# Criss-cross attention over 16 images: fp16 parts of a scaled image, a ring of value tiles, and the row apply behind the values

**Profiler page.** How to read it: one execution, slowest core, us unless ns; L and a number is a source line. 1 busy time by engine, 2 the same in 40 slices (tenths; PEclk the granted TensorE clock), 3 DMA queues, 4 the chain that set the end, 5 groups by cost and what they waited for, 6 DMA issues and landing times.

```text
span 3522.2 us, 68081 instructions
## 1 busy us (share of the span) xinstructions
PE 3091.6 (88%) x24064; PEld 2656.4 (75%) x24064; DVE 2554.9 (73%) x2776; ACT 1953.7 (55%) x3347; POOL 1409.2 (40%) x871
## 2 busy tenths in 40 slices
PE   6989879898798988989889797997979979799895
PEld 5777767777687777877778777786777867777775
DVE  6587685876859767597775867769677695776857
ACT  4646546465474655646556564564636656366462
POOL 4434344343443433443344433444324444254441
PEclk9999999999999999999999999999999999999998
DMA  4383663836539375392744927458384573836636
GB/s 147 87 247 119 160 203 87 259 110 169 191 93 278 91 188 176 101 290 71 202 162 113 277 72 207 154 136 248 78 222 138 145 233 84 247 114 162 210 89 199
DMA packets 514383, 577.70 MB, mean 164 GB/s; under 512 B 37344, under 2 KB 431072, under 8 KB 514016
## 3 DMA queue, kind: packets, MB, share of 16 engines
q1 hardware_dynamic: 493536, 539.36, 53.2%
q10 hardware_dynamic: 20480, 33.57, 3.5%
HBM read 270.80 MB, written 268.44 MB: 153 GB/s over the span
## 4 chain that ended last, share of the span: by engine, by line
PE 63%; DVE 11%; issue 9%; DMA 7%; ACT 4%; POOL 3%; ACTq 2%; SPq 1%; DVEq 0%; POOLq 0%
PE ps L420 14%; PE ps L422 14%; PE ps L421 14%; DVE xs L774 6%; DMA v_ring<-v_dram 6%; PE ps L474 6%; PE ps L475 5%; PE ps L523 3%; PE ps L525 3%; PE ps L524 3%; POOL split_lo L318 2%; ACTq L552 1%; DVE more_lo L318 1%; ACT split_hi L545 1%; DVE split_lo L318 1%
## 5 line engine op out<-in xcount | busy, mean ns | idle before, releaser
L318 POOL TENSOR_TENSOR split_lo<-xs,split_hi 128x1024 fp32r<-128x1024 f32 x288 | 750.2, 2605 | 1396.9 <-ACT split_hi L545 1388.7
L774 DVE SCALAR_TENSOR_TENSOR xs<-ps,out_mul,xs 128x512 f32<-128x512 f32 x1024 | 974.4, 1040 | 97.2 <-PE ps L525 97.2
L720 DVE SCALAR_TENSOR_TENSOR v_rows<-ps,v_mul,v_rows 128x512 f16<-128x512 f32 x512 | 375.2, 748 | 680.6 <-ACT v_rows L604 676.7
L420 PE MATMUL ps<-wv_hi,split_hi 128*128 128x512 f32 x2048 | 812.9, 397 | 10.3 <-POOL split_lo L318 9.8
L422 PE MATMUL ps<-wv_hi,split_lo 128*128 128x512 f32 x2048 | 814.8, 398 | 0.0
L421 PE MATMUL ps<-wv_lo,split_hi 128*128 128x512 f32 x2048 | 810.8, 396 | 0.0
L545 ACT ACTIVATE split_hi<-xs 128x1024 fp32r<-128x1024 f32 x368 | 385.7, 1052 | 387.9 <-PE ps L422 295.1
L604 ACT ACTIVATE v_rows<-ps,v_mul 128x512 f16<-128x512 f32 x512 | 346.5, 683 | 411.8 <-PE ps L422 410.6
L523 PE MATMUL ps<-pt,v_ring 128*128 128x128 f16 x2048 | 384.6, 229 | 201.1 <-DMA v_ring<-v_dram 184.0
L420 PEld LDWEIGHTS ps<-wv_hi,split_hi 128*128 128x128 f32 x2048 | 387.4, 189 | 107.6 <-DVE v_rows L720 17.6
L421 PEld LDWEIGHTS ps<-wv_lo,split_hi 128*128 128x128 f32 x2048 | 387.1, 189 | 94.6
(11 more groups left out here) (90 smaller groups left out, 5943.0 us busy)
## 6 DMA issues: line engine op xcount, KB each, us to landing
xs<-x_dram SPq DMA_DIRECT2D x256, 512.0 KB, 8.8
v_dram<-v_rows SPq DMA_DIRECT2D x1024, 128.0 KB, 2.4
v_ring<-v_dram SPq DMA_DIRECT2D x512, 256.0 KB, 6.6
out_dram<-xs SPq DMA_DIRECT2D x256, 512.0 KB, 6.7
k_high<-k_high ACTq DMA_DIRECT2D x128, 128.0 KB, 4.1
k_low<-k_low ACTq DMA_DIRECT2D x128, 128.0 KB, 4.2
wv_t_sb<-wv_t_dram SPq DMA_DIRECT2D x1, 1024.0 KB, 6.7
wv_sb<-wv_dram SPq DMA_DIRECT2D x1, 1024.0 KB, 9.5
```

The lines of the kernel that those rows point to most:

```text
L318: eng.tensor_tensor(by_row(slot("lo", s)), x_tiles(m, rows_of(s)), by_row(slot("hi", s)).bitcast(F32), ALU.subtract).then_inc(lo_split_poo ...
L420: pe.matmul(dst, lh, rh, start=(c == 0), stop=False)
L720: dve.scalar_tensor_tensor(out=v_tile(m, t)[:, :, P:2 * P], in0=v_bank(t), scalar=v_mul[:, 0:1], in1=v_tile(m, t)[:, :, 0:P], op0=ALU.mult ...
L774: dve.scalar_tensor_tensor(out=place, in0=sums, scalar=out_mul[:, 0:1], in1=place, op0=ALU.mult, op1=ALU.add).then_inc(added, 1)
```

**Starting point.**

| | before |
|---|---|
| time, median of 3 | 3526.51 us (3521.89 to 3536.63) |
| profiled execution | 3524.0 us, span 3522.2 us |
| PE busy | 3091.6 us (88%) |
| VectorE (DVE) busy | 2554.9 us (73%) |
| ScalarE (ACT) busy | 1953.7 us (55%) |
| GpSimd (POOL) busy | 1409.2 us (40%) |
| DMA | 577.70 MB, mean 164 GB/s |
| chain of waits, by engine | PE 63%, DVE 11%, issue 9%, DMA 7%, ACT 4%, POOL 3% |

**Computes.**

```python
# x: (16, 512, 64, 64) float32; Wq, Wk: (64, 512); Wv: (512, 512); biases; gamma
q = einsum('bchw,oc->bohw', x, Wq) + bq
k = einsum('bchw,oc->bohw', x, Wk) + bk
v = einsum('bchw,oc->bohw', x, Wv) + bv
e_h = einsum('bchw,bcgw->bhwg', q, k)      # keys of the same column
e_h = where(eye(64)[:, None, :], -1e30, e_h)   # without the pixel itself
e_w = einsum('bchw,bchu->bhwu', q, k)      # keys of the same row
att = softmax(concatenate([e_h, e_w], 3), 3)
out_h = einsum('bcgw,bhwg->bchw', v, att[..., :64])
out_w = einsum('bchu,bhwu->bchw', v, att[..., 64:])
return gamma[0] * (out_h + out_w) + x
```

**Modification.** The whole image is first scaled by a power of two, taken from its largest magnitude, and its splits, the weights' parts, the queries and the keys are fp16. GpSimd scales the next image in place (8 units), VectorE takes its maxima among the value tiles, and ScalarE scales it back where it adds the bias. The values go to a ring of 16 tiles instead of a whole-image buffer, so both images stay in SBUF, and the next one is loaded while the values are computed; row tiles are applied 14 tiles behind the values; column tiles are read back into the same ring. Row scores stand between the units of queries and keys; column scores are taken column by column. Queries and keys go through a float32 copy (qk_whole) and VectorE makes all of their parts, with the copies of the keys to the other partitions that DMA made before.

```diff
-    RING = 4
+    RING = 16
+    LEAD = 14
+    TURN_AT = (LEAD - 4, LEAD + 4, LEAD + 12)
+    DVE_LO = (5, 8, 11, 14)
+    AMAX_AT = (10, 11, 13, 15, 17, 19, 21, 23)
+    FACTORS_AT = 24
+    ROW_BANKS = (0, 1, 2)
+    COL_BANKS = (0, 4, 6)
...
-        split_lo = sb("split_lo", [P, 2, 2, CH, P], F32R)
+        split_hi = sb("split_hi", [P, SLOTS, 2, CH, P], F16)
+        split_lo = sb("split_lo", [P, SLOTS, 2, CH, P], F16)
+        v_ring = sb("v_ring", [P, RING, CH, 2 * P], F16)
...
             def image(b, m, following):      # SyncE
+                sp.wait_ge(stored, b * 64 + 64)
                 for t in range(HALF):
+                    if t % 2 == 0 and t // 2 < UNITS:
+                        u = t // 2
+                        if following:
+                            load(b + 1, 1 - m, u)
...
                     sp.wait_ge(v_hi, b * HALF + t + 1)
                     sp.wait_ge(v_lo, b * HALF + t + 1)
...
+                    sp.dma_start(v_rows_dram(t), v_ring[:, t % RING].rearrange("p c n -> p (c n)")).then_inc(
+                        v_stored[t % RING], 16)
+                for n in range(HALF // 2):
+                    sp.wait_ge(out_mm, b * TILES + HALF - RING + 2 * n + 2)
...
+                    place = 2 * n % RING
+                    sp.dma_start(v_ring[:, place:place + 2].rearrange("p t c n -> p (t c n)"),
+                                 v_cols_dram(n)).then_inc(col_loaded[place // 2], 16)
...
             def scores(b, n):                # TensorE
...
+                        for keys in (k_high, k_low):
+                            for a in range(2):
+                                queries, moving = (col_pixels(part, t + HALF * a) for part in (q_parts, keys))
+                                dst = ps[64 * a:64 * a + 64, bank, place + 64 * a:place + 64 * a + 64]
+                                last = pe.matmul(dst, queries, moving, start=keys is k_high, stop=keys is k_low)
...
             def image(b, m):
+                for u in range(UNITS):
+                    queries_keys(b, u)
+                    if u >= 3 and u % 2 == 1:
+                        scores(b, (u - 3) // 2)
+                values(b, 0)
+                scores(b, 3)
+                values(b, 1)
+                for n in range(4, S_GROUPS):
+                    scores(b, n)
+                for t in range(2, HALF):
...
+                    values(b, t)
...
+                    if t in TURN_AT:
+                        transposes(b, TURN_AT.index(t))
+                    if t >= LEAD:
+                        apply(b, t - LEAD)
+                for i in range(HALF - LEAD, TILES):
...
+                    apply(b, i)
...
             def image(b, m):                 # VectorE, queries and keys
+                    dve.wait_ge(qk_out, b * UNITS + u + 1)
+                    whole = qk_whole[:, u % 2]
+                    dve.tensor_copy(unit(q_parts[0:64], u), whole[0:64])
+                    dve.tensor_copy(unit(k_high[64:128], u), whole[64:128]).then_inc(qk_hi, 1)
+                    dve.wait_ge(qk_hi, b * 2 * UNITS + 2 * u + 1)
+                    dve.tensor_tensor(unit(q_parts[64:128], u), whole[0:64], unit(q_parts[0:64], u), ALU.subtract)
+                    dve.tensor_tensor(unit(k_low[64:128], u), whole[64:128], unit(k_high[64:128], u),
+                                      ALU.subtract).then_inc(qk_hi, 1)
+                    dve.tensor_copy(unit(k_high[0:64], u), unit(k_high[64:128], u))
+                    dve.wait_ge(qk_hi, b * 2 * UNITS + 2 * u + 2)
+                    dve.tensor_copy(unit(k_low[0:64], u), unit(k_low[64:128], u)).then_inc(qk_ready, 1)
...
+                    if t in AMAX_AT:
+                        amax_of_unit(b + 1, 1 - m, AMAX_AT.index(t))
+                    if t == FACTORS_AT:
+                        image_factors(b + 1, 1 - m)
+                    if t >= LEAD:
+                        row_add(b, m, t - LEAD)
...
+            def scale_unit(b, m, u):         # GpSimd
...
+                rows = x_rows(m, ROWS * u, ROWS)
+                pool.tensor_scalar(rows, rows, x_mul[m][:, 0:1], None, ALU.mult).then_inc(scaled, 1)
...
             def image(b, m):
+                for s in range(ALL_SPLITS):
+                    if not on_dve(s):
+                        low_part(pool, b, m, s).then_inc(lo_split, 1)
...
+                            probabilities_low(b, TURN_AT.index(k), lo_count(b, s))
...
+                for u in range(UNITS):
+                    scale_unit(b + 1, 1 - m, u)
+                for g in range(len(TURN_AT), ALL_SETS):
+                    probabilities_low(b, g, (scaled, (b + 2) * UNITS))
```

More of the change, by code:

```diff
@@ L52, in criss_cross @@
     SPLITS = HALF // 2
[L53 to L63, removed]
-    RING = 4
[L66 to L79, removed]
+    ALL_SPLITS = 2 * SPLITS
+    SLOTS = 4
+    SETS = 4
+    SET = HALF // SETS
+    ALL_SETS = 2 * SETS
+    TILES = 2 * HALF
+    RING = 16
+    LEAD = 14
+    TURN_AT = (LEAD - 4, LEAD + 4, LEAD + 12)
+    DVE_LO = (5, 8, 11, 14)
+    POOL_LO = ALL_SPLITS - len(DVE_LO)
+    S_GROUPS = 8
+    AMAX_AT = (10, 11, 13, 15, 17, 19, 21, 23)
+    FACTORS_AT = 24
+    STATS = 16
+    EXP_AT = 3
+    ROW_BANKS = (0, 1, 2)
+    COL_BANKS = (0, 4, 6)
+    T_BANKS = (3, 3, 3, 3, 3, 2, 3, 2)
+    QK_BANK, V_BANK, V_BANKS = 6, 4, 4
+    FACTORS = 10
+    v_dram = nc.dram_tensor("v_dram", (H, W + 2, 2 * C), F16, kind="Internal").ap()
     with ExitStack() as ctx:
@@ new lines, in on_dve, with lo_count, low_part @@
+        def on_dve(s):
+            return s in DVE_LO
+        def lo_count(b, s):
+            if on_dve(s):
+                return lo_split_dve, b * len(DVE_LO) + sum(on_dve(r) for r in range(s + 1))
+            return lo_split, b * POOL_LO + sum(not on_dve(r) for r in range(s + 1))
+        def low_part(eng, b, m, s):
+            eng.wait_ge(hi_split, b * ALL_SPLITS + s + 1)
+            return eng.tensor_tensor(by_row(slot("lo", s)), x_tiles(m, s % SPLITS), by_row(slot("hi", s)),
+                                     ALU.subtract)
@@ new lines, in split_ready, with queries_keys @@
+                semaphore, value = lo_count(b, s)
+                pe.wait_ge(semaphore, value)
+            def queries_keys(b, u):
+                split_ready(b, 2 * u)
+                split_ready(b, 2 * u + 1)
+                if u >= 2:
+                    pe.wait_ge(qk_out, b * UNITS + u - 1)
+                hi, lo = (part[:, 2 * u % SLOTS:2 * u % SLOTS + 2].rearrange("p s r c n -> p (s r) c n")
+                          for part in (split_hi, split_lo))
+                products(ps[:, QK_BANK + u % 2, :],
+                         [(wqk_hi[:, c], wqk_lo[:, c], hi[:, :, c], lo[:, :, c]) for c in range(CH)]
+                         ).then_inc(qk_mm, 1)
@@ new lines, in scores @@
+            def scores(b, n):
+                pe.wait_ge(qk_ready, b * UNITS + (2 * n + 2 if n < 4 else UNITS))
+                if n >= 2:
+                    pe.wait_ge(s_out, b * S_GROUPS + n - 1)
+                for k in range(SET):
+                    t = SET * (n % 4) + k
+                    bank, place = 2 * (n % 2) + k // 4, P * (k % 4)
+                    if n < 4:
+                        queries, high, low = (part[:, P * t:P * t + P] for part in (q_parts, k_high, k_low))
+                        dst = ps[:, bank, place:place + P]
+                        pe.matmul(dst, queries, high, start=True, stop=False)
+                        last = pe.matmul(dst, queries, low, start=False, stop=True)
+                    else:
+                        for keys in (k_high, k_low):
[3 more added lines that the diff above has]
+                                last = pe.matmul(dst, queries, moving, start=keys is k_high, stop=keys is k_low)
+                last.then_inc(s_mm, 1)
@@ new lines, in values @@
+            def values(b, t):
+                if t % 2 == 0:
+                    split_ready(b, SPLITS + t // 2)
+                if t >= V_BANKS:
+                    pe.wait_ge(v_lo, b * HALF + t - V_BANKS + 1)
+                elif t >= 2:
+                    pe.wait_ge(qk_out, b * UNITS + UNITS - 3 + t - 1 + 1)
+                s = SPLITS + t // 2
+                hi, lo = slot("hi", s)[:, t % 2], slot("lo", s)[:, t % 2]
+                products(ps[:, V_BANK + t % V_BANKS, :],
+                         [(hi[:, c], lo[:, c], wv_hi[:, c], wv_lo[:, c]) for c in range(CH)]).then_inc(v_mm, 1)
@@ new lines, in transposes @@
+            def transposes(b, g):
+                pe.wait_ge(probs, b * 2 + 1 + g // SETS)
+                if g >= 1:
+                    pe.wait_ge(pt_out, b * ALL_SETS + g)
+                if g == 5:
+                    pe.wait_ge(added, b * TILES + HALF)
+                src = s_row if g < SETS else s_col
+                for k in range(SET // 2):
+                    t = SET * (g % SETS) + 2 * k
+                    last = pe.transpose(ps[:, T_BANKS[g], P * k:P * k + P],
```

(150 more changed lines are left out.)

800 lines of the change are left out of this document (298 added, 502 removed).

**Estimate beforehand.** PE was taken to bound the values, VectorE the applies, a four-engine chain the queries, keys and scores. Per image 33 + 14 + 119 + 36 + 4 = 206 us; 3524 - 16 x 14 + 40 = 3340 us, range 3210 to 3510.

**After the run.** Slower: a run takes 107.0% more time than it did.

The changed kernel takes 7298.41 us (median of 4, 7297.65 to 7299.05) against 3524.2 us for the kernel before in the same comparison: ratio 2.0699, 95% interval 2.0662 to 2.0736. The time more than doubled; 3340 us was forecast.

A forecast was written before the change was run, and what follows sets the result against it.

The forecast's parts named there:

- with rows applied 14 tiles behind the values, these reads start some 15 us before the columns. Gain: about 11 us: Column stage: column-tile reads, now first made after the last row tile with a 9.8 us bare wait, would start earlier.
- the 36 us for the columns: Column stage: stays VectorE bound, 32 tiles of 1.06 us, 36 us an image.
- Queries from 37 to 33 us: Query stage: early loading and scaling, four splits made ahead and key copies off DMA queues cut about 37 to 33 us.
- the way to slower: GpSimd scales a whole next image ahead of row set 3's probabilities: 224 us an image, 3630 us; slower overall had 0.12.
- 8 us for its conversions: Query stage, in the slower case only: 8 us an image lost to conversions on VectorE.
- 42 us against 28 us of cover: GpSimd's scaling of the next image, at 2.6 us per 1024 elements, takes 42 us with 28 us to hide it.
- the 4 us for new waits: Whole image: 4 us added to the stages' sum of 202 us.
- my 206: Whole image: 33 + 14 + 119 + 36 = 202 us, and 4 us for new waits: 206 us an image.
- fp16 does not make the values faster: Value stage: the half-width type buys no PE time; 384 matmuls of 0.22 us stay near 84 us.
- 104 (44 + 60): Values with row tiles: 44 us for the first 14 values, 60 us for the rest.
- where I had 14: Scores behind the queries: moved row scores and column scores as 128 matmuls of 64 columns cut 28 us to about 14.
- The adds that I priced at 1.06 us: VectorE's adds when rows and columns are applied: 1.06 us each.
- 81 us and not 40: First image: pays about 40 us, because all of it must be loaded before its scale is known.

**Why the prediction was wrong.**

I forecast 3340 us with a chance of 0.81 for faster, and the kernel took 7298 us, 2.07 times the 3524 us before.

**The main cause is the shape of two DMA patterns.** The change stores each value tile, and reads back each pair of column tiles, by one transfer whose DRAM pattern begins with a dimension of size 2, where the kernel before issued two transfers of 64 partitions. Such a transfer keeps 2 of the 16 DMA engines busy: while these transfers ran the DMA share stood at 0.13 and the rate at 51 to 53 GB/s, where the kernel before reads columns at a share of 1.02 and 251 GB/s. With both issued as two halves of 64 partitions, same bytes and same order, the kernel took 4781 us: 2517 of the 3774 us lost. The same number of transfers, cut so that each kept the leading 2, gave 7522 us; and the kernel before, with nothing but its column reads joined in that way, went from 3522 to 5495 us. The Trainium skill ("DMA: Bandwidth & Descriptors", section "Why a DMA increments its semaphore by 16 and not by 1") states the rule: the number of engines is the largest up to 16 that divides the slowest dimension above one of both patterns. By it a leading 2 gives 2 and a leading 64 gives 16; the shares of 0.13 and of about 1 agree.

**The step that failed: "with rows applied 14 tiles behind the values, these reads start some 15 us before the columns. Gain: about 11 us", and the 36 us for the columns that followed.** I moved the start of the column reads and kept their old rate, without looking at the new pattern, which stands in the whole diff. (Of these 11 us the sum held 8: 36 us of columns, where the kernel before has 44.) The rate failed: at 53 GB/s the 8.4 MB of one image's columns take 158 us, and the stage took 168 where I had 36. The start failed too: the first column read waits until the value tiles in the ring are stored, and began 29 us after the last row tile. The stores, which I gave no term at all, took about 5 us a tile against 3.3 us of PE work beside them, and the last landed 70 us after PE's last value. From the start of the column scores to the first column read 198 us passed (3335 to 3533), and 117 with the halves.

The premise of that step was misread as well. The kernel before does not wait for its last row tile: its first four column pairs are read from 1270 us on, under the row tiles, and the bare wait of 9.8 us comes when the ring of four has to be refilled. Its SyncE shows the first and the later reads (its first column matmul is at 1289.68 us):

```profile
1270.00 1.13 SPq L359 DMA_DIRECT2D v_ring<-v_dram  x2
...
1291.22 29.14 SPq L359 DMA_DIRECT2D v_ring<-v_dram  x24
```

**"Queries from 37 to 33 us" was wrong as well, and the second largest loss.** The stage, which now holds most of the row scores too, took 80 us, and 84 with the DMA mended. The sum counted what was made ahead and had no term for a chain through VectorE; only the way to slower had 8 us for its conversions. VectorE's six conversions of a unit stand ahead of its low part for the next, for which PE waits (38 us of an image), and its copies take 2.2 us in place of 0.29 while GpSimd works. With both transfers as halves, the scalings spread and all low parts on GpSimd the stage was 64 us, and the kernel 342 us shorter than with VectorE's low parts kept, so order was 20 us of it; the remaining distance to the 37 us before is put down to the conversions, by the trace alone.

**The way to slower that I named was there, in a smaller part.** I said that GpSimd's scaling of the next image ahead of a set of the probabilities might take 42 us against 28 us of cover, and with the 8 us an image 224 us. (The 224 leave out the 4 us for new waits that my 206 hold; 206 + 14 + 8 is 228.) With both transfers as halves the scaling took 43.4 us (8 x 5.44 us), and PE stood 33 us: the price was right and the cover too high. With the scalings spread among the probabilities the kernel fell from 4781 to 4364 us. In the change as it stands this stop lies beside the stores of the values, which end 41 us after the scalings, so it is no part of why that one is slow, only of why mending the DMA is not enough. The time came out slower as that branch had it, but by another mechanism.

**What held, and a price that did not.** fp16 does not make the values faster: with the DMA mended, 600 matmuls of values and 18 row tiles fill 102 us, which I had as 104 (44 + 60). Column scores take 10 to 11 us there, where I had 14. The adds that I priced at 1.06 us, rows and columns alike, took 0.74 us for rows and 0.76 for columns: 1.06 was a mean of the kernel before's row adds of 0.76 us and column adds of about 1.35, and VectorE does not bound the columns of the changed kernel. The first image costs more than I said: PE's first matmul is at 109.4 us, against 28.1 before, 81 us and not 40; 43 of them are the eight scalings, all of which stand ahead of the first low part.

**What stays open.** With three things mended (both transfers as halves, the scalings spread, no low part on VectorE) the kernel takes 4023 us, and an image in the middle 241 us against 220: queries 27 us more, scores 14 less, and values, rows and columns together 166 against 158. In the last part, PE's matmuls of the column apply follow one another at 0.11 us at full clock, where the kernel before has 0.056; operand shapes are the same, and the result goes to PSUM with steps of 32 elements in place of runs of 64. The row tiles of the same run, with the same operand shapes and results in runs of 128, follow at 0.056 us too, so the order of the result is the likely cause. The Trainium skill ("PSUM — Partial Sum Buffer", section "Specifications (TRN2)") says that patterns that aren't contiguous slow matmuls; the order of the result alone was not tried.

**What to carry to other kernels.**

Before timing a moved or joined transfer, read the first dimension of both of its patterns: joining two transfers of 64 partitions into one with a leading 2 took the column reads here from 251 GB/s to 53. A DMA share that stands flat at a small fraction of 16 (0.13 is two engines), with the sequencer held at its issues, is the mark of it in a profile, and a control that keeps the number of transfers and changes only the cut tells it from their size. Work put on an idle engine ahead of a short step that others wait for, as the scalings were, costs all of its length that nothing hides: 33 of 43 us here, once the DMA was mended.

**What was not expected of the hardware.**

- The stores held SyncE's queue: one issue (L306) after another took 4.9 us, as long as 256 KB take at 53 GB/s, and the loads of the next image on the same queue were issued between them.
- GpSimd's multiplication of 2048 elements by one factor per partition took 5.44 us, 2.66 ns an element; its subtraction of two inputs took 2.25 us for 1024, 2.19 ns an element. In these two forms one input was not cheaper than two.
- VectorE's fp16 copy of 64x512 took 0.29 us, and 2.1 to 2.2 us beside a GpSimd operation.
- Matmuls into interleaved PSUM columns took twice as long from one to the next. From the timelines of PE at a granted clock of 1.00 (its upper level, 2.4 GHz): first a column tile of the kernel before; then, of the changed kernel with halves, spread scalings and no low part on VectorE, a row tile and a column tile (start, duration; the steps between the starts are the rate):

```profile
1325.14 0.22 PE L525 MATMUL ps<-pt,v_ring 128*128 128x128 f16 x1
1325.20 0.22 PE L523 MATMUL ps<-pt,v_ring 128*128 128x128 f16 x1
```

```profile
2222.63 0.22 PE L436 MATMUL ps<-pt,v_ring 128*128 128x128 f16 x1
2222.68 0.22 PE L437 MATMUL ps<-pt,v_ring 128*128 128x128 f16 x1
...
2261.94 0.31 PE L435 MATMUL ps<-pt,v_ring 128*128 128x128 f16 x1
2262.05 0.31 PE L436 MATMUL ps<-pt,v_ring 128*128 128x128 f16 x1
```
